# Two low weight halves made ahead of the second root's power, and other PSUM banks for the last expert but one

### What is the reference?

```python
x = x + attn(layernorm(x))                    # x: 8 x 1024 x 512, one batch entry per core
h = layernorm(x)                              # (h - mean) / sqrt(var + eps)
prob = softmax(h @ router_w.T + router_b)
mask = top_k(prob, 4)                         # 4 of 16 experts
z = relu(where(mask, h @ w1[e].T + b1[e], 0)) # 512 -> 128 per expert e
x = x + sum_e(z[e] @ w2[:, e].T) + b2         # 128 -> 512 per expert
```

### What does the change do?

In GpSimd's program the low halves of weight pieces 5 and 6 come ahead of `power_h(1)`; the loop behind it starts with piece 7. In the program of TensorE and VectorE block 30 (`NB - 2`) uses banks 0, 2, 3 and 1 in place of 4 to 7. Its matmuls then need no wait for block 29's adds, its last tile waits for ScalarE's read of the last hidden block, and block 31's matmuls wait for block 29's adds, as block 29 was the last to use their banks.

```diff
+        def out_bank(n, t):
+            return bank((0, 2, 3, 1)[t] if n == NB - 2 else B_ACC + t)
...
-                    wait(pe, o_d, (n - 1) * NTT + t + 1 if n else 0)
-                    mm3(bank(B_ACC + t), (hid_hi[i][:, ts], hid_lo[i][:, ts]), (w2_hi[:, e, :], w2_lo[:, e, :]),
+                    wait(pe, o_d, (n - 1 - n // (NB - 1)) * NTT + t + 1 if n not in (0, NB - 2) else 0)
+                    if (n, t) == (NB - 2, NTT - 1):
+                        pe.wait_ge(h_r, NB)
+                    mm3(out_bank(n, t), (hid_hi[i][:, ts], hid_lo[i][:, ts]), (w2_hi[:, e, :], w2_lo[:, e, :]),
                         True, True).then_inc(f2, 1)
...
-                    stt(x1, bank(B_ACC + t), pick[m][:, t * NE + e:t * NE + e + 1], x1, ALU.mult, ALU.add).then_inc(o_d, 1)
+                    stt(x1, out_bank(n, t), pick[m][:, t * NE + e:t * NE + e + 1], x1, ALU.mult, ALU.add).then_inc(o_d, 1)
...
             for n in range(NTT):
                 add_b2(n)
+            pool.wait_ge(w_l, READY_W)
+            for e in range(2):
+                split_w(READY_W + e)
             power_h(1)
             pool.wait_ge(rs2, 8)
-            pool.wait_ge(w_l, READY_W)
             for e in range(NE):
-                if READY_W + e < NW:
+                if e > 1 and READY_W + e < NW:
                     split_w(READY_W + e)
                 t = tile_at("norm", e)
                 if t is not None:
```

### What does the profiler show before the change?

The page is one execution under the profiler, slowest core; times in us unless marked ns, Lnnn a source line. Parts: engine busy times, 40 slices in busy tenths (PEclk is TensorE's granted clock), DMA queues, the critical chain, the costliest instruction groups (busy, mean ns, idle before and its releaser), DMA issues.

```text
span 394.2 us, 5936 instructions; the slowest of 8 cores (390.9 to 394.2 us)
## 1 busy us (share of the span) xinstructions
PE 366.2 (93%) x1876; PEld 205.8 (52%) x1876; DVE 321.1 (81%) x512; ACT 155.7 (39%) x188; POOL 63.5 (16%) x50
## 2 busy tenths in 40 slices
PE   2399999899998999899998998999999999999995
PEld 0386344584786588772344743444454444444441
DVE  2889789969999999999977988988876666666667
ACT  2448623564440062642055466566722222222220
POOL 1211110000000223100034606754410000000000
PEclk9999999999999999999999999999999999999999
DMA  7992337300000003204803401531000200000002
GB/s 178 315 285 75 76 62 221 84 0 0 2 0 1 2 0 82 79 2 116 289 6 107 147 15 53 164 106 56 0 2 2 96 10 2 1 2 0 1 2 107
DMA packets 17097, 27.09 MB, mean 69 GB/s; under 512 B 3109, under 2 KB 8357, under 8 KB 16810
## 3 DMA queue, kind: packets, MB, share of 16 engines
q1 hardware_dynamic: 16130, 23.30, 19.0%
q0 software_dynamic: 640, 3.28, 3.8%
q10 hardware_dynamic: 296, 0.12, 0.1%
HBM read 22.96 MB, written 2.10 MB: 64 GB/s over the span
## 4 chain that ended last, share of the span: by engine, by line
PE 50%; DVE 28%; issue 10%; DMA 4%; POOL 4%; ACT 2%; DVEq 1%; ACTq 0%; POOLq 0%; SPq 0%
PE ps L392 13%; PE ps L394 13%; PE ps L393 13%; PE ps L580 5%; PE ps L468 3%; DMA inw_f<-in_in_w 2%; DVE xres L1387 2%; DVE prod L1096 2%; DVE y_parts L1193 2%; POOL rstd L1470 2%; DMA consts<-in_consts 1%; POOL y L1460 1%; DVE xt_lo L992 1%; PE ps L594 1%; DVE stats L937 1%
## 5 line engine op out<-in xcount | busy, mean ns | idle before, releaser
L1387 DVE SCALAR_TENSOR_TENSOR xres<-ps,pick,xres 128x512 f32<-128x512 f32 x128 | 86.8, 742 | 0.3 <-DVE rstd L932 0.3
L468 PE MATMUL ps<-z,fwd 128*128 128x256 f32 x256 | 56.9, 381 | 3.8 <-DVE prod L1100 1.7
L877 ACT ACTIVATE relu<-ps,b 128x512 f32<-128x512 f32 x32 | 22.0, 687 | 91.6 <-PE ps L394 91.6
L1373 DVE TENSOR_TENSOR hid_lo<-relu,hid_hi 128x512 f16<-128x512 f32 x32 | 25.9, 811 | 39.0 <-ACT hid_hi L880 39.0
L468 PEld LDWEIGHTS ps<-z,fwd 128*128 128x128 f32 x256 | 48.1, 190 | 12.5 <-issue 6.2
L392 PE MATMUL ps<-ht_hi,w_hi 128*128 128x512 f16 (+1 forms) x136 | 49.8, 366 | 0.1
L394 PE MATMUL ps<-ht_hi,w_lo 128*128 128x512 f16 (+1 forms) x136 | 49.8, 366 | 0.0
L393 PE MATMUL ps<-ht_lo,w_hi 128*128 128x512 f16 (+1 forms) x136 | 49.8, 366 | 0.0
L392 PE MATMUL ps<-w_hi,hid_hi 128*128 128x512 f16 x128 | 48.5, 379 | 0.8 <-DVE xres L1387 0.6
L394 PE MATMUL ps<-w_hi,hid_lo 128*128 128x512 f16 x128 | 48.5, 379 | 0.0
L393 PE MATMUL ps<-w_lo,hid_hi 128*128 128x512 f16 x128 | 48.5, 379 | 0.0
(11 more groups left out here) (181 smaller groups left out, 564.9 us busy)
## 6 DMA issues: line engine op xcount, KB each, us to landing
wst<-in_w1t SPq DMA_DIRECT2D x8, 512.0 KB, 3.9
wst<-in_w2t SPq DMA_DIRECT2D x8, 512.0 KB, 3.8
x_sb<-in_x SPq DMA_DIRECT2D x8, 256.0 KB, 8.1
inw_f<-in_in_w SPq DMA_DIRECT2D x2, 1024.0 KB, 12.4
decay<-in_decay SPq DMA_DIRECT2D x4, 512.0 KB, 14.4
xres<-in_x SPq DMA_DIRECT2D x8, 256.0 KB, 7.7
out<-xres SPq DMA_DIRECT2D x8, 256.0 KB, 2.1
inw_f<-in_in_w SPq DMA_DIRECT2D x2, 512.0 KB, 9.9
```

Source lines behind the costliest of these rows:

```text
L468: last = mm(o, fwd[:, at, :], z[Z_OF[kind, h]][:, pos, src, :], start=src == 0, stop=src == 1)
L877: fn(relu[n % 2][:, :], bank(B_HID[n % 3]), ACT.Relu, bias=b1[:, n % NE:n % NE + 1]).then_inc(h_r, 1)
L1373: tt(hid_lo[n % NHB][:, :], relu[n % 2][:, :], hid_hi[n % NHB][:, :], ALU.subtract).then_inc(h_l, 1)
L1387: stt(x1, bank(B_ACC + t), pick[m][:, t * NE + e:t * NE + e + 1], x1, ALU.mult, ALU.add).then_inc(o_d, 1)
```

### What were the times without the change?

| what | value |
|---|---|
| time, median of 3 runs | 395.47 us (395.08 to 395.76) |
| the profiled execution: its time / span of its slowest core (7) | 395.73 / 394.2 us |
| TensorE busy | 366.2 us (93%) |
| VectorE busy | 321.1 us (81%) |
| ScalarE busy | 155.7 us (39%) |
| GpSimd busy | 63.5 us (16%) |
| mean granted TensorE clock, core 7 / core 0 | 0.998 / 1.000 |
| ScalarE's high halves of pieces 5 and 6 done | 230.05 and 235.23 us |
| GpSimd makes the low halves of pieces 0 and 1 | 203.78 to 208.01 us |
| GpSimd makes the low halves of pieces 5, 6, 7 | 241.19 to 247.68 us |
| VectorE hands GpSimd the input of the second root | 238.61 us |

### What happened to the run time?

The kernel needs nearly the same time, 0.33% less.

The changed kernel takes 394.19 us, the kernel before 395.48 us, both medians of six runs. The ratio is 0.9967 with a 95% interval of 0.9952 to 0.9982: 1.3 us faster. The forecast was 394.2 us.

A forecast was written before the change was run, and what follows sets the result against it. The prediction took TensorE to set the pace where the change acts, with VectorE's last twelve updates before the last store. GpSimd's part gains 1.25 us, the banks 0: 395.47 - 1.25 = 394.2 us, range 393.6 to 394.9.

The forecast's parts named there:

- What bounds the stretch: TensorE sets the pace from 217 us and carries the 1.2 to 1.3 us gained at xn to the end.
- The moved low halves have room: On GpSimd, two low halves from 230.05 and 235.23 us end near 237.4 us, before the root's input at 238.6.
- The rival: Moved low halves slow VectorE's statistics or adds ahead of the root by about 1.3 us: 395.5 us; within 0.2% 0.13.
- The banks: Four other banks remove TensorE's 0.6 us wait near 384 us; counted 0, as VectorE's last twelve updates have no gap.

### Why was the prediction right?

The main cause: before the change VectorE wrote the first normalised tile of the second half, xn, while GpSimd made low weight halves, and that took 1.88 us in place of 0.54 us. TensorE, for which the profile names no other wait from 217 us to 384 us, waited 1.3 us for the tile. With two of the three low halves moved ahead of the root's power, GpSimd is quiet when xn is written. The kernel went from 395.48 to 394.19 us, ratio 0.9967 (0.9952 to 0.9982).

- **What bounds the stretch.** The prediction said that TensorE sets the pace and carries 1.2 to 1.3 us to the end. From the start of xn to VectorE's last twelve updates it was 139.90 us before and 138.57 us after, 1.33 us less, on all eight cores to within 0.01 us. xn itself became 1.34 us shorter. What counts is that TensorE waits for just this tile: the next normalised tile still takes 1.31 us after the change, beside a low half, and TensorE doesn't wait for it.
- **Contention, not lateness.** With only one low half ahead of the power and two behind it, xn took 1.82 us and the kernel 394.96 us against 395.32 us before, ratio 0.9992 (0.9976 to 1.0007). When, in addition, the last low half was held until xn was written, the stretch fell from 139.84 to 138.57 us, the same as after the change, although no low half came earlier. (That total wasn't measured closely enough for 1 us; cores 0 to 3 agree on the stretch to 0.01 us.) Nor does the gain come from the low half of the hidden layer (hid_lo), which VectorE makes right behind xn: with only one low half ahead it took 0.68 us in place of 2.61 us, and nothing was gained.
- **The Trainium skill's account.** The Trainium skill, "SBUF — State Buffer", section "Who interferes with whom", says that a tensor_scalar can take the port pair that VectorE shares with GpSimd, and that whichever engine starts first keeps it for its whole instruction while the other is blocked. The traces agree that xn waits out the low half under which it starts: with one low half ahead xn started at 242.94 us and ended at 244.76 us, the low half at 244.47 us; in the changed kernel the next xn started at 252.82 us and ended at 254.13 us, the low half at 253.84 us. Both times it ended 0.29 us behind the low half, while a whole xn alone takes 0.54 us, so a part of it isn't held up; which part, no run shows.
- **The moved low halves have room.** The prediction put them at 230 and 235 us, done near 237.4 us. They ran at 230.00 and 235.18 us and ended at 237.31 us, and GpSimd still waited 1.25 us for the root's input.
- **The rival.** The strongest way to no gain was that the moved low halves slow VectorE's statistics or adds as they had slowed xn. The statistics took 1.28 us for two, with and without them, and the adds of a block 2.72 us for four. hid_lo, which does lose time beside a low half (2.61 us in place of 0.69 us), wasn't weighed; it was spared because the moved low halves, 230.00 to 232.14 us and 235.18 to 237.31 us, happen to miss it at 233.04 and 238.35 us. The same section of the Trainium skill's "SBUF — State Buffer" says that an instruction of VectorE with at most one input in SBUF, outside the two-port modes, does not contend with GpSimd; these statistics, and the adds, whose second tile comes from PSUM, agree with that.
- **The banks.** The prediction counted 0, since VectorE's last twelve updates already run without a gap. With GpSimd's part alone and the banks as before, the kernel took 393.7 us against 395.32 us, ratio 0.9957 (0.9939 to 0.9975), so the banks are not needed for the gain. With the banks alone the stretch was 139.91 us, and from the start of the twelve updates to the end it was 10.5 us, in both as before the change. As predicted, they removed TensorE's 0.6 us wait near the end, on all eight cores, and its last matmul starts 5.1 us after the first of the twelve updates in place of 5.9 us. It gained nothing, as VectorE sets the end there: 7.99 us for the twelve updates with either set of banks. In the times themselves an effect of the banks below some tenths of a us can't be seen.
- **The last digit is luck.** The forecast of 394.2 us lies within 0.1 us of the measured 394.19 us, but four of the changed kernel's six executions spread from 393.75 to 394.24 us, and the interval of the ratio is 1.2 us wide. What carries the prediction is the size of the gain: 1.25 us forecast, 1.33 us in the stretch.

### What carries over to other kernels?

Look for an instruction of VectorE that is slower than its twins while GpSimd is busy, and ask whether a saturated engine waits for just that one; here one tile out of eight was worth 1.3 us of 395, and the tiles behind it, which are slow too, nothing. Work of GpSimd that has slack goes into its idle time ahead of such a tile, and it is the overlap that has to go, not the work's lateness. A short wait of TensorE near the end is worth nothing when VectorE's updates behind it already run without a gap.

### What did the runs show of the hardware beyond what was expected?

The loss goes in both directions. In the kernel that held the last low half until xn was written, VectorE started the low half of the hidden layer (hid_lo, two inputs in SBUF) at 245.65 us, and the low half of a weight piece that GpSimd started at 245.94 us took 2.39 us in place of 2.13 us. The other way around, with the banks alone changed, a hid_lo beside running low halves took 2.61 us in place of 0.69 us. VectorE's mean for a hid_lo fell from 811 to 752 ns with the change, which is 32 x 0.059 = 1.9 us less work, and none of it moved the end beyond xn's 1.33 us.
